# Edge keys brought to every partition by broadcast DMAs instead of TensorE transposes, and the opening's sums in another order

**Trace summary.** One profiled execution on the slowest core, in us unless ns is written; L12 is line 12 of the kernel. 1 busy time (PEld: TensorE's weight loads), 2 busy tenths in 40 slices (PEclk: granted clock), 3 DMA queues, 4 the chain that ended last, 5 costly groups with the idle time before them and its releaser, 6 DMA issues.

```text
span 605.3 us, 9476 instructions
## 1 busy us (share of the span) xinstructions
PE 582.6 (96%) x3486; PEld 540.9 (89%) x3486; DVE 407.0 (67%) x758; ACT 271.5 (45%) x452; POOL 220.1 (36%) x253
## 2 busy tenths in 40 slices
PE   2999999999999999999999999999989999999996
PEld 1999999999999997778999999888779999888885
DVE  5999996776778668998878643433795333525455
ACT  4533325333354449998245555322364333424211
POOL 5958888875869934666001000000020000000013
PEclk9999999999999999999999999999999999999999
DMA  9997656679985792002546454534153334553002
GB/s 233 293 331 139 123 117 127 126 156 245 251 180 152 128 164 47 2 2 36 110 115 123 107 161 130 168 113 139 36 104 93 114 111 136 163 179 110 2 23 82
DMA packets 109228, 78.24 MB, mean 129 GB/s; under 512 B 46713, under 2 KB 101860, under 8 KB 109184
## 3 DMA queue, kind: packets, MB, share of 16 engines
q1 hardware_dynamic: 95872, 62.21, 38.7%
q0 software_dynamic: 13104, 15.42, 14.3%
q10 hardware_dynamic: 208, 0.03, 0.0%
HBM read 70.68 MB, written 6.96 MB: 128 GB/s over the span
## 4 chain that ended last, share of the span: by engine, by line
PE 82%; DVE 8%; ACT 5%; issue 2%; DMA 1%; SPq 0%; DVEq 0%; ACTq 0%
PE ps L1321 25%; PE ps L1322 25%; PE ps L1323 25%; ACT b_hi L720 2%; DVE b_lo L1025 2%; PE ps L1570 1%; PE ps L1585 1%; DMA x_sb<-in_x_dram 1%; DVE stats L895 1%; PE ps L1360 1%; PE ps L1640 1%; DVE x_sb L1201 1%; DVE ring_lo L891 1%; ACT tmp L713 1%; DVE b_lo L1192 1%
## 5 line engine op out<-in xcount | busy, mean ns | idle before, releaser
L1321 PE MATMUL ps<-a_hi,ring_hi 128*128 128x384 f32 (+1 forms) x352 | 118.6, 337 | 0.6 <-DVE a_lo L938 0.5
L1323 PE MATMUL ps<-a_lo,ring_hi 128*128 128x384 f32 (+1 forms) x352 | 117.8, 335 | 0.0
L1322 PE MATMUL ps<-a_hi,ring_lo 128*128 128x384 f32 (+1 forms) x352 | 117.7, 335 | 0.0
L889 DVE TENSOR_TENSOR ring_lo<-raw,ring_hi 128x1024 fp32r<-128x1024 f32 (+2 forms) x56 | 67.3, 1219 | 54.6 <-ACT ring_hi L595 54.5
L595 ACT ACTIVATE ring_hi<-raw 128x1024 fp32r<-128x1024 f32 (+2 forms) x56 | 57.5, 1047 | 57.7 <-PE ps L1323 57.7
L488 POOL DMA_INDIRECT cells<-rows,place x48 | 74.4, 1550 | 22.2 <-issue 11.8
L891 DVE TENSOR_TENSOR ring_lo<-ps,ring_hi 128x1024 fp32r<-128x1024 f32 x56 | 67.3, 1204 | 4.5 <-ACT ring_hi L600 4.4
L882 DVE STREAM_TRANSPOSE ps<-raw 128x1024 f32<-128x1024 f32 x56 | 70.0, 1251 | 0.5 <-DMA raw<-in_L_gnn_wq_dram 0.2
L1321 PEld LDWEIGHTS ps<-a_hi,ring_hi 128*128 128x128 f32 (+1 forms) x352 | 65.9, 187 | 1.2 <-issue 0.7
L1322 PE MATMUL ps<-ring_hi,d_act 128*128 128x512 f32 (+2 forms) x172 | 66.2, 385 | 0.0
L1322 PEld LDWEIGHTS ps<-a_hi,ring_lo 128*128 128x128 f32 (+1 forms) x352 | 65.9, 187 | 0.1
(11 more groups left out here) (253 smaller groups left out, 1281.1 us busy)
## 6 DMA issues: line engine op xcount, KB each, us to landing
raw<-in_L_gnn_W_dram SPq DMA_DIRECT2D x22, 512.0 KB, 3.7
raw<-in_L_gnn_W_self_dram SPq DMA_DIRECT2D x16, 512.0 KB, 4.4
raw<-in_L_gnn_W_neigh_dram SPq DMA_DIRECT2D x16, 512.0 KB, 4.2
cells<-d_act POOLq DMA_DIRECT2D x24, 192.0 KB, 6.6
raw<-in_L_gnn_wq_dram SPq DMA_DIRECT2D x32, 128.0 KB, 5.5
raw<-in_L_gnn_wiq_dram SPq DMA_DIRECT2D x32, 128.0 KB, 6.2
raw<-in_L_gnn_wk_dram SPq DMA_DIRECT2D x32, 128.0 KB, 2.7
raw<-in_L_gnn_wik_dram SPq DMA_DIRECT2D x32, 128.0 KB, 3.0
```

The lines of the kernel that those rows point to most:

```text
L889: eng.tensor_tensor(d, r, as32(h), ALU.subtract).then_inc(w_lo, 1)
L1321: eng.matmul(out_, l[0], r[0], start=first, stop=False)
L1322: eng.matmul(out_, l[1], r[0], start=False, stop=False)
L1323: return eng.matmul(out_, l[0], r[1], start=False, stop=last)
```

**Starting point.**

- time, median of 3 runs: 607.37 us (607.26 to 607.83)
- the profiled execution: 607.16 us, span 605.3 us
- PE (TensorE matmul) busy: 582.6 us, 96% of the span
- DVE (VectorE) busy: 407.0 us, 67%
- ACT (ScalarE) busy: 271.5 us, 45%
- POOL (GpSimd) busy: 220.1 us, 36%
- granted TensorE clock: 0.998 of full speed
- chain that ended last: PE 82%, DVE 8%, ACT 5%, DMA 1%

**Task.**

```python
h = relu(layernorm(x))
q, k, v = h @ wq.T + bq, h @ wk.T + bk, h @ wv.T + bv
q2, k2, v2 = q @ wiq.T + biq, k @ wik.T + bik, v @ wiv.T + biv      # 16 heads of 64
mask = full((N, N), -inf); mask[src, dst] = softplus(edge_type_weights)[edge_type - 1]   # the last edge of a pair wins
attn = softmax(q2 @ k2.T * scale + mask)
x = x + (attn @ v2) @ wo.T + bo
# later layers sum edge counts and edge weights over equal (src, dst) pairs
```

**Modification.**

- The key list is written once to DRAM, and four broadcast DMAs from GpSimd's queue (`fan_keys`) bring 1536 keys each to all partitions. `find_same` reads them from SBUF. The 48 key transposes of TensorE are gone.
- The sums of two pieces share one PSUM bank, and `fill_rows` does two pieces at once, every second unit.
- On TensorE the opening transposes the first two tiles of x into all five banks before it waits for the third; units 0 and 1 are taken product by product, in the order 0 high by high, 0 low by high, (the small transposes of biases and edge lists), 1 high by high, 0 high by low, 1 low by high, 1 high by low. Units 2 and 3 are taken product by product too.
- The small transposes move from before unit 0 into that order, and ScalarE's copies of them behind the high part of unit 1. On VectorE the low part of unit 0 moves behind all of the activations' low parts, and tile 1's coefficients ahead of tile 2's statistics.
- The weight loads of units 1 to 3 wait until all of x has landed.

```diff
+    CHUNK = 3
+    U_PAIR = 2
...
+        key_list = nc.dram_tensor("key_list", [E], F32, kind="Internal")
+        key_rows = [tmp[:, 0:CHUNK * BANK], tmp[:, CHUNK * BANK:2 * CHUNK * BANK], cells_own[:, 0:CHUNK * BANK],
+                    tmp[:, 0:CHUNK * BANK]]
+        assert U_DUPS == CHUNK * len(key_rows) and U_DUPS % U_PAIR == 0
+
+        def sums_of(u, units):
+            c = u % U_PAIR * 4 * GU
+            return ps[:, 6 + u // U_PAIR % 2, c:c + 4 * GU * units]
...
             eng.wait_ge(x_in[0], 16)
-            for s in range(SLOTS):
+            load_turned(0, 0, 0)
+            eng.wait_ge(x_in[NT - 1], 16)
+            for s in range(1, SLOTS):
                 load_turned(0, s, s)
...
+            eng.wait_ge(ids_flat, 1)
+            eng.dma_start(key_list[:].rearrange("(g p) -> g p", p=P), stage[:, 4 * P:5 * P]).then_inc(keys_out, 16)
             eng.wait_ge(blank_up, 1)
+
+            def fan_keys(c):
+                keys = slice(c * CHUNK * BANK, (c + 1) * CHUNK * BANK)
+                eng.dma_start(key_rows[c], key_list[keys].partition_broadcast(P)).then_inc(keys_in[c], 16)
+
...
+            eng.wait_ge(keys_out, 16)
+            eng.wait_ge(t_up, KT)
+            fan_keys(0)
...
-            for c in range(1, CHAINS):
-                clear(c)
+            clear(1)
+            fan_keys(1)
+            clear(2)
+            fan_keys(2)
 
             for g in range(G):
                 c, turn = g % CHAINS, g // CHAINS
-                eng.wait_ge(rows_up, g // GU + 1)
+                eng.wait_ge(rows_up, g // (U_PAIR * GU) + 1)
+                if g == U_PAIR * GU:
+                    eng.wait_ge(keys_read, CHUNK * GU)
+                    fan_keys(3)
                 if turn:
                     eng.wait_ge(added[c], 16 * turn)
...
-            eng.wait_ge(turned_small, 1)
-            eng.activation(bias[:, :], ps[:, 4, 0:NB], ACT.Copy).then_inc(small_read, 1)
-            eng.activation(idx[:, :, :], ps[:, 4, P:P + 5 * G].rearrange("p (a g) -> p a g", a=5), ACT.Copy)\
-               .then_inc(small_read, 1)
             turn_hi(0, range(3, KT), a_t)
             hi_of_unit(1, 1)
+            eng.wait_ge(turned_small, 1)
+            eng.activation(bias[:, :], ps[:, 6, 0:NB], ACT.Copy).then_inc(small_read, 1)
+            eng.activation(idx[:, :, :], ps[:, 6, P:P + 5 * G].rearrange("p (a g) -> p a g", a=5), ACT.Copy)\
+               .then_inc(small_read, 1)
             eng.wait_ge(small_read, 2)
 
...
                 if t == 1:
                     coefs(0, 0)
-            coefs(0, 1)
+                    coefs(0, 1)
             norm_tile(0, 2)
             flip(0, 0, 16 * QUADS)
-            turn_lo(0, range(0, 3), a_t)
-            lo_of_unit(0, 0)
-            turn_lo(0, range(3, 6), a_t)
+            turn_lo(0, range(0, 5), a_t)
             eng.wait_ge(t_lo, 5)
             flip(1, 1, 16 * QUADS)
-            turn_lo(0, range(6, KT), a_t)
+            turn_lo(0, range(5, KT), a_t)
+            lo_of_unit(0, 0)
             lo_of_unit(1, 1)
...
             def find_same(u):
                 if u == 0:
                     eng.wait_ge(small_read, 2)
-                eng.wait_ge(keys_up, u + 1)
+                if u % CHUNK == 0:
+                    eng.wait_ge(keys_in[u // CHUNK], 16)
+                if u >= 2:
+                    eng.wait_ge(shares_up, u - 1)
                 for j in range(GU):
                     g = GU * u + j
-                    eng.scalar_tensor_tensor(same_key[:, u % 2, j, :], ps[:, 6 + u % 2, j * P:(j + 1) * P],
+                    m = u % CHUNK * BANK + j * P
+                    eng.scalar_tensor_tensor(same_key[:, u % 2, j, :], key_rows[u // CHUNK][:, m:m + P],
                                              idx[:, 4, g:g + 1], onward[:, :], ALU.is_equal, ALU.mult,
                                              accum_out=alike[:, g:g + 1]).then_inc(keys_read, 1)
 
             def fill_rows(u):
-                g4 = slice(GU * u, GU * (u + 1))
-                eng.wait_ge(keys_read, GU * (u + 1))
+                g4 = slice(GU * u, GU * (u + U_PAIR))
+                eng.wait_ge(keys_read, GU * (u + U_PAIR))
                 link(eng.tensor_scalar(last_of[:, :], alike[:, g4], 1.0, None, ALU.is_equal))
                 link(eng.scalar_tensor_tensor(moved[:, :], idx[:, 4, g4], outside[:, 0:1], last_of[:, :], ALU.subtract,
                                               ALU.mult))
                 eng.tensor_scalar(place[:, g4], moved[:, :], outside[:, 0:1], None, ALU.add)
-                eng.wait_ge(shares_up, u + 1)
-                sums = ps[:, 6 + u % 2, 0:4 * GU].rearrange("p (g a) -> p g a", a=4)
+                eng.wait_ge(shares_up, u + U_PAIR)
+                sums = sums_of(u, U_PAIR).rearrange("p (g a) -> p g a", a=4)
                 eng.tensor_copy(rows[:, g4, 1], sums[:, :, 0])
                 eng.tensor_reduce(rows[:, g4, 2], sums[:, :, 1:4], mybir.AxisListType.X, ALU.add).then_inc(rows_up, 1)
...
                         flip(u + 3, (u + 3) % SLOTS, 16 * QUADS * ((u + 3) // SLOTS + 1))
                         lo_of_unit(u + 2, (u + 2) % SLOTS)
                         turned_out(L, u, o, o % SLOTS)
-                        if 2 <= u < U_DUPS + 2:
-                            fill_rows(u - 2)
+                        if 3 <= u < U_DUPS + 2 and u % U_PAIR:
+                            fill_rows(u - 3)
                         if 1 <= u <= U_DUPS:
                             find_same(u - 1)
                 elif L == 4:
...
             def turn(n, tiles, norm):
 
                 banks = TURN_BANKS[n // KT]
+                first = range(len(banks))
+                for t in range(NT - 1):
+                    wait_normed(eng, norm, t)
+                    for k in first:
+                        eng.transpose(ps[:, banks[k], t * P:(t + 1) * P], tmp_n[:, t, k * P:(k + 1) * P], ident[:, :])
+                wait_normed(eng, norm, NT - 1)
                 for k in tiles:
-                    if k >= len(banks):
+                    if k not in first:
                         eng.wait_ge(t_lo, n + k - len(banks) + 1)
                     for t in range(NT):
-                        if k == 0:
-                            wait_normed(eng, norm, t)
+                        if k in first and t < NT - 1:
+                            continue
                         tr = eng.transpose(ps[:, banks[k % len(banks)], t * P:(t + 1) * P], tmp_n[:, t, k * P:(k + 1) * P],
                                            ident[:, :])
                     tr.then_inc(t_up, 1)
 
             def small():
                 eng.wait_ge(bias_in, 16 * 9)
-                eng.transpose(ps[:, 4, 0:NB], bias_rows[:, :], ident[0:NB, 0:NB])
+                eng.wait_ge(t_lo, KT)
+                eng.transpose(ps[:, 6, 0:NB], bias_rows[:, :], ident[0:NB, 0:NB])
                 eng.wait_ge(ids_flat, 1)
                 for j in range(5):
-                    tr = eng.transpose(ps[:, 4, P + j * G:P + (j + 1) * G], stage[:, j * P:(j + 1) * P],
+                    tr = eng.transpose(ps[:, 6, P + j * G:P + (j + 1) * G], stage[:, j * P:(j + 1) * P],
                                        ident[0:G, 0:G])
                 tr.then_inc(turned_small, 1)
 
-            turn(0, range(0, 3), 0)
-            small()
-            turn(0, range(3, KT), 0)
-
-            def keys(u):
-
-
-                if u >= 2:
-                    eng.wait_ge(rows_up, u - 1)
-                for j in range(GU):
-                    g = GU * u + j
-                    tr = eng.transpose(ps[:, 6 + u % 2, j * P:(j + 1) * P],
-                                       idx[:, 4, g:g + 1].to_broadcast([P, P]), ident[:, :])
-                tr.then_inc(keys_up, 1)
-
+            turn(0, range(KT), 0)
 
             def shares_of(u):
                 if u == 0:
                     eng.wait_ge(codes_up, 1)
+                if u >= 2 * U_PAIR and u % U_PAIR == 0:
+                    eng.wait_ge(rows_up, u // U_PAIR - 1)
                 eng.wait_ge(keys_read, GU * (u + 1))
                 for j in range(GU):
-                    mm = eng.matmul(ps[:, 6 + u % 2, 4 * j:4 * j + 4], same_key[:, u % 2, j, :],
+                    mm = eng.matmul(sums_of(u, 1)[:, 4 * j:4 * j + 4], same_key[:, u % 2, j, :],
                                     shares[:, GU * u + j, :], start=True, stop=True)
                 mm.then_inc(shares_up, 1)
 
...
-            def turned_unit(L, u, s, bank_free=True, x_split=False):
+            def one_pass(u, act, weight):
+                acc, first, last = ps[:, 4 + u % 2, 0:N], act == 0 and weight == 0, weight == 1
+                eng.wait_ge(w_lo if weight else w_hi, u + 1)
+                if first and u >= 2:
+                    eng.wait_ge(acc_free, u - 1)
+                for k in range(KT):
+                    if u == 0 and not last:
+                        eng.wait_ge(t_lo if act else t_hi, k + 1)
```

(37 more changed lines are left out.)

**Effect.** New time over old: 1.0044, so close to no change.

The changed kernel takes 609.68 us (median of 20 runs, 607.48 to 612.93) and the kernel before 607.43 us (median of 20, 605.55 to 608.34). The ratio is 1.0044, 95% interval 1.0032 to 1.0056: slower by about 0.4%, 2.3 us. The profiled execution took 609.64 us, with a span of 607.8 us against 605.3 us before.

A forecast was written before the change was run, and what follows sets the result against it. TensorE and VectorE were both taken as full where edges are treated, VectorE then setting the pace. Gains of 5 us there, 1 us in the opening and 0.5 us from held loads sum to 6.5 us: 601.0 us, range 598.0 to 605.0.

The forecast's parts named there:

- The saving per unit: Edge-treating stretch, 30 to 70 us: 12 units each 0.35 to 0.49 us shorter, 4.2 to 5.9 us, say 5.
- The opening: First units: product order gains 1 us and loads held back 0.5 us.
- the new order of products: First unit's matmul, at 17.11 us behind its low weights, can start some 2 us earlier; put at 1 us.
- the held loads: Opening: loads held back gain 0.5 us of the 1.54 us that VectorE waited for the last x tile.
- The DMA traffic: DMA engines saturated until 50 us: first broadcast queued behind a 1.5 MB table clear; only its own lateness was sized.
- a stall of 1 to 3 us at the first broadcast: VectorE at the first broadcast: a smaller loss of 1 to 3 us, called likelier than the 609 us case.
- The strongest way to slower: First broadcast lands some 8 us late, near 26 us; VectorE stops, TensorE lacks weights; about 609 us; slower at all 0.08.

**Why the prediction was wrong.**

The forecast was 601.0 us, and the change measured 609.68 us against 607.43 us before. What made it slower is the traffic of three of the four broadcasts, issued at 18.6, 29.5 and 34.8 us, while the DMA engines are full; the fourth follows at 62.8 us. They delay the weight blocks of units 7 and 8 (a unit is the product for 128 output features), VectorE waits 2.0 and 3.8 us for them, TensorE then stands for 1.15 and 4.10 us, and it runs at the lower of its two clock levels for some 3.5 us behind the longer gap. With these broadcasts, and the write of the key list that they read, added to the kernel before, it took 615.35 us against 607.38 us; with the same broadcasts issued after the table clears, from 64.5 us on, 607.11 us against 606.85 us; and with a sixth of the key bytes the changed kernel took 604.86 us against 606.85 us. The cause is thus shown from both sides.

The profiles show it in one stretch, from ScalarE's output of unit 1 to that of unit 13 (us), beside the bytes that were broadcast before 50 us and the opening from the statistics of x's last tile to the output of unit 1:

| kernel | broadcast before 50 us | opening | unit 1 to 13 |
|---|---|---|---|
| before | 0 | 17.2 | 57.1 |
| before, broadcasts after the clears | 0 | 17.2 | 57.1 |
| before, with the new opening alone | 0 | 17.7 | 57.1 |
| before, broadcasts among the clears | 2.36 MB | 17.2 | 65.9 |
| changed, one broadcast of 1024 keys | 0.52 MB | 17.7 | 54.4 |
| changed, one broadcast of 1536 keys | 0.79 MB | 17.7 | 55.7 |
| changed, broadcasts cut in thirds | 2.36 MB | 17.7 | 57.9 |
| changed | 2.36 MB | 17.7 | 60.0 |

**The saving per unit: its size right, its pace-setter wrong.** The prediction took 0.35 to 0.49 us for each of 12 units off, because TensorE loses its key transposes (0.49 us) and VectorE half of `fill_rows` (0.36 us); TensorE's unit was to fall to 4.26 us, and VectorE to set the pace at 4.4 us. (Its VectorE figure does not follow from its own rows: 4.88 - 0.36 is 4.52 us.) Where the changed kernel does not wait, from unit 7 to unit 13, it takes 26.4 us in place of 28.7 us, 0.38 us a unit, and over 12 units that would be 4.6 us. But TensorE is busy all of that time: it sets the pace itself, at 4.38 us in place of 4.75 us, because its four transposes had held it for 0.39 us and not 0.49 us, and VectorE has 4.34 us. `find_same` costs the same from SBUF as it did from PSUM, 0.27 us from one to the next in both traces.

**The opening, put at a gain of 1.5 us: wrong, it costs 0.5 us.** The prediction gave 1 us to the new order of products and 0.5 us to the held loads. From the statistics of x's last tile to the output of unit 1 the old order takes 17.2 us in three profiles and the new one 17.7 us in five. TensorE starts its first product 0.6 us earlier after that row (7.59 against 8.21 us), but then the conversions pace it, and the small transposes, which the kernel before had done ahead of unit 0, stand between the products. VectorE's work up to the low part of unit 1 ends at 21.27 us in the changed kernel and 21.59 us before, but TensorE comes to the product that needs it only at 24.21 us. The held loads bring nothing that shows: with them the statistics of x's last tile start at 8.1 to 9.8 us in five profiles, with free ones at 8.0 to 9.3 us in three. With the opening alone the kernel took 608.15 us against 607.38 us (ratio 0.9998 to 1.003).

**The DMA traffic: the step that failed.** The prediction saw that the DMA engines' share was over 1.0 until 50 us, but charged the new 3.1 MB only to the broadcasts' own arrival: "a stall of 1 to 3 us at the first broadcast". That stall is 0.8 us. It put the delay of all other transfers at nothing, and this is the one that pays. The weight loads share the engines and are asked for by VectorE in order, one block a unit. In the changed kernel the block issued at 27.4 us took 20.5 us to land. The size can be estimated from the profile before: three broadcasts bring 3 x 0.79 = 2.36 MB, and the DMA engines, full, move 308, 364 and 238 GB/s in the three windows from 20 to 50 us, 303 in the mean, so what is queued there comes some 2.36 MB / 0.303 MB per us = 7.8 us later. The first of these windows (the last three columns are granted clock, DMA share and GB/s):

```profile
20.00:30.00 10.00, 9.91 (x58) 9.55 (x58) 9.79 (x18) 4.34 (x6) 8.79 (x24) 1.00 1.08 308
```

Units 6 and 7 took 15.9 us in place of the 8.8 us that two units take at the pace of the others: 7.1 us lost. Over units 1 to 13, which would take 57.1 - 4.6 = 52.5 us, the changed kernel lost 7.5 us, and with broadcasts of 0.52 and 0.79 MB it lost 1.9 and 3.2 us, where the same estimate gives 1.7 and 2.6 us. The kernel before lost 8.8 us by 2.36 MB. That they agree so closely is partly luck, since the slack of the loads, the order of TensorE's queue and the slow clock are all in the loss.

The Trainium skill states the sharing on the page "DMA: Bandwidth & Descriptors", section "Issuing engines are not separate DMA queues": DMAs started by ScalarE, SyncE or GpSimd run on the same 16 engines and interleave. The traces agree: the broadcasts come from GpSimd's queue and the weights from SyncE's, and the median landing of the blocks of wiq, the second matrix, goes from 6.2 to 9.0 us (that of wq, which begin earlier, stays at 5.5 us).

**The slow clock behind the gap: not thought of.** After 4.10 us without work TensorE takes 0.30 to 0.32 us to a matmul in place of 0.17 us, from 53.6 to 57.3 us, with a granted clock of 0.50 from 54 to 57 us. Some 12 matmuls in 3.8 us instead of 2.1 us cost 1.7 us. The length of the gap alone does not tell when it comes. The clock fell to 0.50 also behind a gap of 3.41 us (the kernel before with the broadcasts) and of only 1.70 us (the changed kernel with its broadcasts in thirds), and stayed at 1.00 behind 2.26 us in the first of these, 3.02 us with one broadcast of 1536 keys and 1.85 us with one of 1024. What decides it stays open.

**The sum.** Saved: 12 x 0.38 = 4.6 us. Lost: 7.5 us between units 1 and 13, the slow clock included, and 0.5 us in the opening. In the profiles x's last tile also came 0.8 us earlier in the changed kernel than before, which is not the change's doing as far as the eight profiles tell. That is +2.6 us, what the profiles show from unit 13 on; the medians of the runs differ by 2.3 us. Without the 7.5 us the same sum gives 4.1 us faster, an estimate, where the forecast had 6.5 us.

**The strongest way to slower, as put:** the first broadcast is some 8 us late and a full VectorE never catches up, 609 us. The number came near, which is luck, for the mechanism was another: the first broadcast was 0.8 us late (and the clear ahead of it, put at 1.5 MB, is nine transfers of 192 KB, nearly 1.8 MB). Cutting the broadcasts in thirds, which makes the first keys later (2.2 us of wait) and the packets shorter, took 609.92 us, about the same as the change.

What stays open: how much of the loss is due to each of the three early broadcasts, how much to the length of their packets, and how far the clears themselves hold back a kernel with a faster pace. With a sixth of the bytes VectorE still waits 2.4 us for weights.

**What to carry to other kernels.**

Before a transfer is put in place of compute, look up the stretch in which it runs. Where the DMA share is near 1.0, divide its bytes by the GB/s of that stretch, and add the result to the landing time of the other loads, those of other queues too: here that gave 7.8 us, and 7.5 and 8.8 us were lost. An in-order engine that waits for one of those loads passes the delay on. A compute saving spread over many units (here 0.38 us each) is easily outweighed by one such wait, above all if TensorE falls to its lower clock. The same bytes can be free at another time, here some 45 us later, so the first thing to try is their time.

When two profiles are compared, split the difference at the arrival of the input. The first two units came 0.3 us earlier here and looked like a gain of the new opening; measured from the arrival of x's last tile they were 0.5 us slower, in every one of five profiles.

**What the runs showed of the hardware.**

- A broadcast read of one short DRAM list to 128 partitions counts with its full written size: 3.1 MB more HBM reads in the changed kernel's profile (73.83 against 70.68 MB). Cut into destination rows of 2 KB it made 768 packets of 4 KB, uncut (rows of 6 KB) 512 of 6 KB; the total time was about the same (609.92 and 609.68 us).
- Gaps of 1.70, 3.41 and 4.10 us in TensorE's work were followed by a granted clock of 0.50 for some 3 us, gaps of 1.85, 2.26 and 3.02 us were not.
- Comparing from SBUF in place of PSUM did not change the pitch of a 128x128 VectorE comparison with accumulation: 0.27 us.
- Scatters with accumulation that nearly all go to the same 128 rows are slow. In the kernel whose pieces were all compared with the keys of the first broadcast they waited 54.6 us for each other in 20 waits between 80 and 300 us, where the ordinary pattern kept GpSimd's issue at 1.85 us each. Why was not tried.
